# Stage ahead of a bidirectional GRU rebuilt: order decision on 128 partitions, some channel sums on TensorE, wider evacuations

**Profile.** How to read it: one execution, slowest core, us unless ns; L and a number is a source line. 1 busy time by engine, 2 the same in 40 slices (tenths; PEclk the granted TensorE clock), 3 DMA queues, 4 the chain that set the end, 5 groups by cost and what they waited for, 6 DMA issues and landing times.

```text
span 1705.5 us, 61621 instructions
## 1 busy us (share of the span) xinstructions
PE 1599.2 (94%) x21570; PEld 1208.7 (71%) x21570; DVE 1475.5 (87%) x9135; ACT 1163.8 (68%) x6271; POOL 57.2 (3%) x126
## 2 busy tenths in 40 slices
PE   3659999999999999999999999999999999999997
PEld 2437777777777777777777777777777777777775
DVE  7879999888888888888888888888888888888887
ACT  6736666666666666666666666666666666666666
POOL 5520000000000000000000000000000000000000
PEclk9755555555555555555555555555555555555555
DMA  5200000000000000000000000000000000000000
GB/s 169 75 7 11 12 15 12 13 13 12 15 12 15 12 15 12 14 12 12 14 12 9 13 13 12 15 11 14 13 13 13 13 13 12 15 12 14 12 13 16
DMA packets 40103, 31.05 MB, mean 18 GB/s; under 512 B 3448, under 2 KB 37624, under 8 KB 39800
## 3 DMA queue, kind: packets, MB, share of 16 engines
q1 hardware_dynamic: 39800, 27.13, 5.4%
HBM read 18.73 MB, written 8.39 MB: 16 GB/s over the span
## 4 chain that ended last, share of the span: by engine, by line
DVE 70%; ACT 21%; issue 7%; PE 1%; DMA 0%; SPq 0%; POOL 0%; DVEq 0%; ACTq 0%; POOLq 0%
DVE state L897 30%; ACT drive L504 20%; DVE bank L886 17%; DVE halves L906 12%; DVE big L878 3%; DVE seq L862 2%; DVE stats L734 1%; DVE xin L878 1%; DVE weighted L760 1%; DVE drive L913 1%; DVE moments L739 0%; DMA gamma_row<-in_gamma 0%; PE bank L600 0%; PE bank L547 0%; PE bank L551 0%
## 5 line engine op out<-in xcount | busy, mean ns | idle before, releaser
L600 PEld LDWEIGHTS bank<-halves,wsplit 128*128 128x128 f16 x18432 | 647.7, 105 | 395.2 <-DVE halves L906 283.0
L600 PE MATMUL bank<-halves,wsplit 128*128 128x16 f16 x18432 | 834.8, 181 | 39.3 <-DVE halves L906 35.8
L897 DVE TENSOR_TENSOR_SCAN state<-gain,drive 128x48 f32<-128x48 f32 x2048 | 526.9, 257 | 164.8 <-ACT drive L504 5.8
L600 PE MATMUL bank<-seq,wcomb 128*128 128x128 f32 x1536 | 593.1, 483 | 0.0
L504 ACT ACTIVATE drive<-bank 128x16 f32<-128x16 f32 x2048 | 394.2, 192 | 267.9 <-DVE bank L886 2.8
L498 ACT ACTIVATE rpair<-bank 128x16 f32<-128x16 f32 x2048 | 379.3, 185 | 226.4 <-PE bank L600 226.4
L886 DVE TENSOR_TENSOR_SCAN bank<-rpair,bank 128x32 f32<-128x32 f32 x2048 | 454.0, 222 | 3.7 <-ACT rpair L498 3.7
L906 DVE SCALAR_TENSOR_TENSOR halves<-state 128x32 f16<-128x32 f32 x2048 | 401.3, 196 | 35.5
L501 ACT ACTIVATE gain<-bank 128x16 f32<-128x16 f32 x2048 | 392.7, 192 | 0.0
L600 PEld LDWEIGHTS bank<-seq,wcomb 128*128 128x128 f32 x1536 | 386.2, 312 | 0.4 <-DVE seq L862 0.4
L913 DVE SCALAR_TENSOR_TENSOR drive<-gain,state 128x16 f32<-128x16 f32 x2046 | 366.0, 179 | 0.0
(11 more groups left out here) (115 smaller groups left out, 224.2 us busy)
## 6 DMA issues: line engine op xcount, KB each, us to landing
xin<-in_x SPq DMA_DIRECT2D x16, 512.0 KB, 3.5
big<-in_x SPq DMA_DIRECT2D x96, 64.0 KB
out<-big SPq DMA_DIRECT2D x96, 64.0 KB
xin<-in_x SPq DMA_DIRECT2D x32, 64.0 KB
out<-xin SPq DMA_DIRECT2D x32, 64.0 KB
wih<-in_wiht SPq DMA_DIRECT2D x2, 384.0 KB
con<-in_consts SPq DMA_DIRECT2D x1, 424.0 KB, 5.0
whh<-in_whht SPq DMA_DIRECT2D x2, 192.0 KB
```

The lines of the kernel that those rows point to most:

```text
L600: return nc.tensor.matmul(o, w, m, start=start, stop=True, skip_group_check=True)
L897: v.tensor_tensor_scan(state[:, d, ring, :], gain[:, e, cols], drive[:, e, cols], 0.0, ALU.mult, ALU.subtract).then_inc(state_ready[d], 1)
```

**Starting point.**

| | before |
|---|---|
| time, median of three runs | 1703.14 us |
| time of the profiled execution | 1707.31 us |
| span of the profiled execution | 1705.5 us |
| busy: PE / DVE / ACT / POOL | 1599.2 / 1475.5 / 1163.8 / 57.2 us |
| chain that ended last: DVE / ACT / issue / PE | 70% / 21% / 7% / 1% |
| mean granted TensorE clock (share of full speed) | 0.519 |

**Task.**

```python
# x: (16, 32, 32, 128) float32
mu = x.mean(-1, keepdims=True)
var = ((x - mu) ** 2).mean(-1, keepdims=True)
xn = (x - mu) / jnp.sqrt(var + 1e-05) * ln_gamma + ln_beta
gray = xn.mean(-1)[:, None]
gp = jnp.pad(gray, ((0, 0), (0, 0), (1, 1), (1, 1)), mode='reflect')
grad_h = jnp.abs(gp[:, :, :, 2:] - gp[:, :, :, :-2])
grad_v = jnp.abs(gp[:, :, 2:, :] - gp[:, :, :-2, :])
grad_h = _resize_linear_axis(grad_h, Hx, axis=2)      # 34 -> 32
grad_v = _resize_linear_axis(grad_v, Wx, axis=3)
grad_d = (grad_h + grad_v) * 0.5
grad_a = jnp.abs(grad_h - grad_v)
scores = jnp.concatenate([_avgpool3_mean(g) for g in (grad_h, grad_v, grad_d, grad_a)], axis=1)
h1 = jax.nn.relu(scores @ mlp_w1.T + mlp_b1)
idx = jnp.argmax(jax.nn.softmax(h1 @ mlp_w2.T + mlp_b2, axis=-1), axis=-1)
seq_h = xn.reshape(Bx, Hx * Wx, C)
seq_v = jnp.swapaxes(xn, 1, 2).reshape(Bx, Hx * Wx, C)
seq = jnp.where((idx == 1)[:, None, None], seq_v, seq_h)   # one order per image
z = seq @ in_w.T + in_b
yf = _gru_dir(z @ gru_wih_f.T + gru_bih_f, gru_whh_f, gru_bhh_f, False)   # 1024 steps, 128 units
yb = _gru_dir(z @ gru_wih_b.T + gru_bih_b, gru_whh_b, gru_bhh_b, True)
y = jnp.concatenate([yf, yb], axis=-1) @ out_w.T + out_b
return x + y.reshape(Bx, Hx, Wx, C)
```

**Modification.** The loops over images are written out  For 13 of the 16 images, three of the eight channel sums of a partition are taken by TensorE, as products of the evacuated `seq` with a column of ones. The two halves of an image go to one PSUM pair of 1,024 columns, and ACT evacuates it with one instruction in each order. The decision works on 128 partitions of 8 tokens: shifts, differences, resizing and pooling across partitions are products with constant matrices, and every partition computes the mask itself. The products of the input weights are spread over images 8 to 11, the norm of the recurrent weights and the folded bias over images 10 to 14, and the float16 split goes from POOL to ACT and DVE. Of the constants, the first 128 columns are loaded ahead of image 2, the rest with the parameters.

```diff
...
-    bank = [ctx.enter_context(nc.psum_tensor(f"bank{i}", [P, 512], F32)) for i in range(8)]
+    pair = [ctx.enter_context(nc.psum_tensor(f"bank{i}", [P, 1024], F32)) for i in range(4)]
+    bank = [pair[i // 2][:, 512 * (i % 2):512 * (i % 2 + 1)] for i in range(8)]
...
-        for dst, src in ((con[:, :], consts), (gb[:, 0:1], gamma), (gb[:, 1:2], beta),
+        for dst, src in ((con[:, 0:P], consts[:, 0:P]), (gb[:, 0:1], gamma), (gb[:, 1:2], beta),
...
+            (con[:, P:C_END], consts[:, P:C_END]),
...
-        w_all = whh[:, :, :].rearrange("p d n -> p (d n)")
-        parts = [wsplit[:, k].rearrange("p d n -> p (d n)") for k in range(3)]
-        g.wait_ge(square_set, 1)
-        link(g.tensor_scalar(w_all, w_all, sk[:, 0:1], None, ALU.mult))
-        link(g.tensor_copy(parts[0], w_all))
-        g.tensor_scalar(parts[2], parts[0], -1.0, None, ALU.mult)
-        g.tensor_tensor(parts[1], w_all, parts[0], ALU.subtract).then_inc(weights_set, 1)
...
+        def evacuate_rows(n):
+            act.wait_ge(xT_set, n + 1)
+            act.activation(seq[:, n, :].rearrange("c (p j) -> c p j", j=TPP),
+                           pair[n % 2][:, :].rearrange("c (j p) -> c p j", j=TPP),
+                           ACT.Identity, bias=gb[:, 1:2], scale=gb[:, 0:1]).then_inc(seq_set, 1)
+
+        def evacuate_columns(n):
+            act.activation(seq_v[:, n, :].rearrange("c (m j h) -> c j m h", m=WD // TPP, j=TPP),
+                           pair[n % 2][:, :].rearrange("c (j h m) -> c j m h", j=TPP, m=WD // TPP),
+                           ACT.Identity, bias=gb[:, 1:2], scale=gb[:, 0:1]).then_inc(seq_set, 1)
...
+        for n in range(B):
+            normalise(n)
+            if n > 0:
+                evacuate_rows(n - 1)
+            if n < B - 1:
+                deviation(n + 1)
+            if n > 0:
+                evacuate_columns(n - 1)
...
+        act.activation(parts[0], w_all, ACT.Identity, scale=sk[:, 0:1]).then_inc(high_set, 1)
+        act.activation(parts[2], w_all, ACT.Identity, scale=sk[:, 1:2]).then_inc(weights_set, 1)
...
+        def transposes(n):
+            pe.wait_ge(xhat_pool, n + 1)
+            pe.wait_ge(xhat_act, n + 1)
+            if n >= 2:
+                pe.wait_ge(seq_set, 2 * n - 2)
+            for j in range(TPP):
+                ins = nc.tensor.transpose(pair[n % 2][:, j * P:(j + 1) * P], xin[:, n % SLOTS, j, :], identity)
+            ins.then_inc(xT_set, 1)
+
+        def gray_columns(n):
+            pe.wait_ge(seq_set, 2 * n + 1)
+            tokens = seq[:, n, :].rearrange("c (p j) -> c p j", j=TPP)
+            for j in range(TPP - J_PE, TPP):
+                at = n * J_PE + j - (TPP - J_PE)
+                ins = one(bank[4][:, at:at + 1], tokens[:, :, j], ones[:, 0:1])
+            ins.then_inc(gray_mm, 1)
...
+        for n in range(B):
+            transposes(n)
...
+            if 2 <= n < N_PE + 2:
+                gray_columns(n - 2)
+            if n == 8:
+                pe.wait_ge(w_in, 16 * N_PARAM)
+            if 8 <= n < 12:
+                products((n - 8) // 2, n % 2)
...
         pe.wait_ge(gray_set, 1)
...
+        one(halo[:, 0, :], matrix(C_LEFT), gray[:, :, TPP])
+        one(halo[:, 0, :], matrix(C_LEFT_EDGE), gray[:, :, 2], start=False)
+        one(halo[:, 1, :], matrix(C_RIGHT), gray[:, :, 1])
+        one(halo[:, 1, :], matrix(C_RIGHT_EDGE), gray[:, :, TPP - 1], start=False).then_inc(halo_mm, 1)
+
+        pe.wait_ge(halo_set, 1)
+        one(across_v, matrix(C_DIFF), gray[:, :, :].rearrange("p b j -> p (b j)")).then_inc(diff_mm, 1)
+        pe.wait_ge(horiz_set, 1)
+        one(across_h, matrix(C_RESIZE), horiz.rearrange("p b j -> p (b j)")).then_inc(resize_mm, 1)
...
-        pe.wait_ge(weights_set, 1)
+        pe.wait_ge(weights_set, 2)
...
+            for j in range(TPP - J_PE if n < N_PE else TPP):
+                ins = v.scalar_tensor_tensor(out=weighted[:, j, :], in0=xin[:, n % SLOTS, j, :], scalar=1.0, in1=gamma_row[:, :],
+                                             op0=ALU.mult, op1=ALU.mult, accum_out=gray[:, n, 1 + j:2 + j])
...
+        for n in range(B):
+            if n < B - 1:
+                statistics(n + 1)
+            if n > 0:
+                gray_sums(n - 1)
+            if n < B - 1:
+                scales(n + 1)
...
+        link(v.tensor_tensor(across, gray[:, :, 2:TPP + 2], gray[:, :, 0:TPP], ALU.subtract))
+        absolute(horiz, across).then_inc(horiz_set, 1)
+        dve.wait_ge(diff_mm, 1)
+        link(v.tensor_copy(vert[:, :, :], bank[5][:, P:P + B * (TPP + 2)].rearrange("p (b j) -> p b j", b=B)))
+        absolute(vert, vert).then_inc(vert_set, 1)
+        dve.wait_ge(vert_set, 1)
+        for k in range(3):
+            tap = con[:, C_WEIGHTS + k * TPP:C_WEIGHTS + (k + 1) * TPP].unsqueeze(1).to_broadcast([P, B, TPP])
+            ins = v.tensor_tensor(taps[:, k], vert[:, :, k:k + TPP], tap, ALU.mult)
...
+        dve.wait_ge(high_set, 1)
+        v.scalar_tensor_tensor(out=wsplit[:, 1].rearrange("p d n -> p (d n)"), in0=whh[:, :, :].rearrange("p d n -> p (d n)"),
+                               scalar=sk[:, 0:1], in1=wsplit[:, 0].rearrange("p d n -> p (d n)"),
+                               op0=ALU.mult, op1=ALU.subtract).then_inc(weights_set, 1)
...
+        v.tensor_tensor(below[:, 0, :], lg[:, 0, :], lg[:, 1, :], ALU.is_lt)
+        link(v.tensor_tensor(below[:, 1, :], lg[:, 2, :], lg[:, 3, :], ALU.max))
+        link(v.tensor_tensor(below[:, 2, :], below[:, 1, :], lg[:, 1, :], ALU.is_le))
+        link(v.tensor_tensor(mask[:, :], below[:, 0, :], below[:, 2, :], ALU.mult))
...
```

More of the change, by code:

```diff
@@ L34 @@
 JA = 2
+J_PE = 3
+N_PE = 13
 BIG = 1.5 * 2.0 ** 12
-TINY = 3.0 * 2.0 ** -24
 NORM_MIN = 2.0 ** 5
@@ L51 @@
 C_IDENT = 0
[L52 to L61, removed]
+C_LEFT = C_IDENT + P
+C_LEFT_EDGE = C_LEFT + P
+C_RIGHT = C_LEFT_EDGE + P
+C_RIGHT_EDGE = C_RIGHT + P
+C_DIFF = C_RIGHT_EDGE + P
+C_RESIZE = C_DIFF + P
+C_WEIGHTS = C_RESIZE + P
+C_POOL = C_WEIGHTS + 3 * TPP
+C_IND = C_POOL + 3 * TPP * 4
 C_END = C_IND + 2 * P
@@ L70, in shape_constants @@
     t[:, C_IDENT:C_IDENT + P] = np.eye(P)
[L71 to L77, removed]
+    resize = np.zeros((H, H))
+    taps = np.zeros((WD, 3))
+    edge = np.full(H, 3.0)
+    edge[[0, H - 1]] = 2.0
     for i in range(H):
@@ L83, in shape_constants @@
             row = k - 1
+            taps[i, row - i + 1] += v
             row = -row if row < 0 else (2 * (H - 1) - row if row > H - 1 else row)
[L85 to L93, removed]
+            resize[row, i] += v
+    pool_h = resize @ edge
+    share = 1.0 / (9.0 * H * WD)
+    per_row = P // H
+    weights = t[:, C_WEIGHTS:C_WEIGHTS + 3 * TPP].reshape(P, 3, TPP)
+    pool = np.zeros((P, 3, TPP, 4))
+    for p in range(P):
+        h, k = divmod(p, per_row)
+        if k > 0:
+            t[p - 1, C_LEFT + p] = 1.0
+        else:
+            t[p, C_LEFT_EDGE + p] = 1.0
+        if k < per_row - 1:
+            t[p + 1, C_RIGHT + p] = 1.0
+        else:
+            t[p, C_RIGHT_EDGE + p] = 1.0
+        if 0 < h < H - 1:
+            t[p + per_row, C_DIFF + p] = 1.0 / C
+            t[p - per_row, C_DIFF + p] = -1.0 / C
+        for h2 in range(H):
+            t[p, C_RESIZE + h2 * per_row + k] = resize[h, h2] / C
+        for j in range(TPP):
+            w = k * TPP + j
+            weights[p, :, j] = taps[w]
+            pool[p, 0, j, 0] = pool_h[h] * edge[w] * share / C
+            pool[p, 1, j, 1] = edge[h] * pool_h[w] * share
+            pool[p, 0:2, j, 2] = 0.5 * pool[p, 0:2, j, 0:2].sum(-1)
+            pool[p, 2, j, 3] = edge[h] * edge[w] * share
+    t[:, C_WEIGHTS:C_WEIGHTS + 3 * TPP] = weights.reshape(P, 3 * TPP)
+    t[:, C_POOL:C_POOL + 3 * TPP * 4] = pool.reshape(P, 3 * TPP * 4)
     ind = t[:, C_IND:C_IND + 2 * P].reshape(P, TB, 2, B)
@@ L281, in _, with load_image @@
     def _(sp):
[L283 to L293, removed]
-        for dst, src in ((con[:, :], consts), (gb[:, 0:1], gamma), (gb[:, 1:2], beta),
+        def load_image(n):
+            if n >= SLOTS:
+                sp.wait_ge(gray_sum, n + (1 - SLOTS))
+                sp.wait_ge(xT_set, n + (1 - SLOTS))
+            sp.dma_start(xin[:, n % SLOTS].rearrange("p j c -> p (j c)"), x_part[n]).then_inc(x_in[n % SLOTS], 16)
+        load_image(0)
+        load_image(1)
+        for dst, src in ((con[:, 0:P], consts[:, 0:P]), (gb[:, 0:1], gamma), (gb[:, 1:2], beta),
                          (gamma_row[:, :], gamma.rearrange("c a -> a c").to_broadcast((P, C)))):
             sp.dma_start(dst, src).then_inc(first_in, 16)
-        load_image(0, 2, False)
-        load_image(0, 3, False)
+        load_image(2)
+        load_image(3)
         params = (
@@ L306, in _ @@
             (mlp1[:, :], w1t), (mlpb1[:, :], b1), (mlp2[:, :], w2t),
-            (mlpb2[:, :], b2.to_broadcast((B, 4))),
+            (mlpb2[:, :], b2.to_broadcast((P, 4))),
             (bih_col[:, :, :], bih), (bhh_col[:, :, :], bhh), (bias_col[:, 8:9], out_b),
```

(165 more changed lines are left out.)

215 lines of the change are left out of this document (84 added, 131 removed).

**Predicted.** The recurrence (1594 of 1705.5 us) was left unchanged; ahead of it DVE was taken to set the pace of image loop and decision. Loop 7, start 1 and decision 16 sum to 24 us: 1703 - 24 = 1679 us, range 1672 to 1688.

**Outcome.** Faster: a run takes 1.2% less time than it did.

The changed kernel took 1683.16 us, the median of four runs (1681.93 to 1683.98), beside 1703.65 us for the kernel before: ratio 0.9878, 95% interval 0.9861 to 0.9895. That is 20.5 us less, inside the range of the prediction (1672 to 1688) and 4.2 us above its forecast of 1679. Measured once more in a later session, the same kernel took 1679.40, 1681.14 and 1683.88 us beside 1705.24 us for the kernel before (ratio 0.9849, 0.9825 to 0.9873), which is 24.1 us less.

What follows compares the result with a forecast made beforehand.

Steps and rivals of the forecast that it cites:

- DVE's own decision work bounds the tail: Decision ahead of the recurrence: DVE's work on 32 partitions is the path; on 128 the tail takes 13 to 14 us, not 30.
- ACT limits once DVE is relieved, and the wide evacuations make up for it: Image loop: with DVE at some 3.3 us ACT limits; two evacuations instead of four take it from 4.2 to about 3.8 us.
- Three sums less on DVE, 1.1 us per image: Image loop: taking three of eight sums from DVE removes 3 x (297 + 80 ns) = 1.1 us per image, leaving some 3.3 us.
- 0.5 us per image, 7 us for the loop: Image loop: as transposes must wait for a whole image's evacuation, 0.5 us per image is credited, 14 x 0.5 = 7 us.
- 1 us from a shorter load of constants at the start: Start of the kernel: the shorter constants load ahead of image 0 gives about 1 us.
- The recurrence unchanged: Recurrence: 1594 of 1705.5 us, code and shapes not touched, PE clock already at half speed, so left unchanged.
- The other side: Recurrence: a step 2% longer through other buffer addresses or instruction loading costs 32 us, giving 1711 us; slower 0.02.

**Why the prediction was right in its time, and where its steps failed.**

The prediction was 1679 us (1672 to 1688), by 16 us from the decision at the end of the stage ahead of the recurrence (the prephase), 7 from the loop over the images and 1 from an earlier start; measured were 1683.16 us, 20.5 us less than before, and 24.1 us less in a second session.

**The main cause.** VectorE (DVE) paced most of the prephase, before and after, and the change took work from it: DVE was busy 22.7 of the 28.75 us of the old tail (from the last normalised image to the recurrence's first input product), and the new tail takes 13.92 us; an image takes 3.67 instead of 4.52 us in the loop. Beside this, a block of products on TensorE that had stopped the loop was spread. The first input product starts at 85.06 us instead of 112.78, 27.7 us earlier. In one account from single profiles, each part counted after the one above it is undone:

| part | us | shown by |
|---|---|---|
| decision on 128 instead of 32 partitions, pooling on TensorE | 10.0 | with the old decision put back alone: tail 23.89 instead of 13.92 us |
| rest of the tail, weight preparation moved among it | 4.9 | tail of before 28.75, with only the decision undone 23.89; at least 3.0 of it are DVE operations that ran slowly beside POOL (GpSimd) |
| three of eight sums to TensorE | 5.4 | with all sums back on DVE the last image is normalised at 76.59 instead of 71.14 us (73.03 in a second profile, which makes 3.6) |
| input products spread over four images | 4.8 | with sums, evacuations and block undone the last image is normalised at 81.43, with the sums alone undone at 76.59 us; one distance between images of 9.5 instead of 4.3 us |
| wide evacuations alone | 0 | with evacuations of 512 columns again the last image is normalised at 71.01 us, and the kernel takes 1680.78 us in all |
| rest of the loop and the start | 2.6 | what remains to before's 84.03 us; a DVE wait of 2.2 us in 14 images, gone with the written-out loops, fits most of it |

The first two parts depend on the order in which they are counted: with the weight split alone back on POOL beside the new decision the tail was 14.89 us, so there the split costs 1.0 us and not up to 4.9.

**DVE's own decision work bounds the tail: right, and the term of 16 us nearly so (14.8), though a third of it had another cause.** The prediction held that DVE's operations on 32 partitions are the path and shrink on 128. The reduction over 32x1536 elements took 2.70 us and the three weightings ahead of it 3.3 us; a step over 128x128 elements takes 0.29 us, and the tail came out at 13.92 us, as forecast (13 to 14). But the estimate laid all on DVE's narrow chain. With the old decision put back alone only 10.0 us were lost, and 4.6 of these are the reduction and the weightings, which went to TensorE. Part of the rest is that POOL's split of the weights ran beside the old chain and lengthened it: the three weightings took 3.32 us beside it and 1.89 us without it. The step also set the end of normalisation at ACT's 81.45 us, while POOL ended its share at 84.03, and the start of the recurrence at the bias products (111.42) instead of the first input product (112.78); the two errors cancel but for 1.2 us (30.0 for 28.75).

**"ACT limits once DVE is relieved, and the wide evacuations make up for it": wrong.** The trace counts an ACT instruction as busy for 0.77 us where the next one starts after 0.66, so summed busy times (4.2 us per image) overstate what the engine needs. The row from which the prediction started said so too: ACT busy 19.3 us in five images is 3.86 us per image. With the narrow evacuations put back ACT runs back to back in 3.61 us per image, and DVE's 3.67 us still rules. The wide evacuations gave ACT slack that nothing used.

**Three sums less on DVE, 1.1 us per image: over-counted in the same way.** The prediction added 297 ns for a sum and 80 ns for its read-out and came to 3.3 us of DVE per image. In the trace of before a sum starts 0.21 us after the one ahead of it, with the read-out beside it:

```profile
15.76 0.28 DVE L760 SCALAR_TENSOR_TENSOR weighted<-xin,gamma_row 128x128 f32<-128x128 f32 x1
15.97 0.08 DVE L760 DVE_READ_ACCUMULATOR weighted<-xin,gamma_row 128x1 f32 x1
15.97 0.28 DVE L760 SCALAR_TENSOR_TENSOR weighted<-xin,gamma_row 128x128 f32<-128x128 f32 x1
```

With all sums back on DVE the distance between images rose from 3.67 to 4.30 us: three sums are worth 0.63 us.

**0.5 us per image, 7 us for the loop: too small, and it left out the block of products.** The undisturbed distance between images fell from 4.52 to 3.67 us, 0.85 us. And the stretch from which the pace was read, 12.67 to 35.27 us, ends before the block of 10 us on TensorE that held the loop up by some 4 us between 49.42 and 57.87 us. Against this, the faster loop began to wait for its loads (3.1 us), which the prediction did not foresee. The last image was normalised 12.9 us earlier (11.0 in the second profile) where 8 were credited for loop and start. That the sum fell so near is in part luck: the loop gave about 5 us more than credited, and the recurrence took about 4 back in the first pair of profiles.

**1 us from a shorter load of constants at the start: not shown.** The third image's statistics start at 12.59 us before and, in seven profiles of kernels with the shorter load, anywhere between 11.80 and 12.93 us.

**The recurrence unchanged: right to within 1 to 4 us, and open there.** In the one profile of before it took, from the first input product to the end, 1592.7 us, in seven of the changed kernel and of variants of it 1593.4 to 1596.6 us. That is why 27.7 us in the prephase became 23.8 us in the two profiled spans, and 20.5 us between medians. The changed kernel itself showed 1596.6 and 1594.9 us in two profiles, so part of it is the difference between executions; whether the rest belongs to the change was not settled.

**The other side.** The warning was a recurrence step 2% longer (1711 us). It came out longer by 0.25% at most.

**What to carry to other kernels.**

Read the pace of an engine from the distance between the starts of its instructions in steady state, not from the sum of their busy times (here 0.66 us from start to start for an evacuation counted as 0.77 us on ACT, 0.21 us for a sum counted as 0.38 us on DVE), and read it over the whole loop, not over the stretch that looks clean. A chain of small steps on 32 partitions at the end of a stage is worth spreading over all 128, and a block of work put between two turns of a loop is worth spreading over several turns if the engine runs in order. Before an engine is relieved, look at which one is next: here ACT at 3.61 us, the loads, and TensorE while it had input products to do, all stood right behind DVE.

**What the runs showed of the hardware.**

Some DVE operations slow down beside POOL. With POOL scaling and splitting the weights in SBUF, a product over 32x256 elements took 1.48 us instead of 0.41, an absolute value over 32x512 took 1.19 instead of 0.68, and in the changed kernel with the split put back on POOL a subtraction over 128x64 took 0.66 instead of 0.23 us; a reduction with one input beside the same POOL instruction stayed at 0.26 us. Other operations with two inputs kept their time: a sum over 32x512 elements beside the scaling took 0.68 us, as without POOL. The Trainium skill, page "SBUF — State Buffer", section "Who interferes with whom", says that a DVE instruction with two SBUF inputs contends with a GpSimd instruction that reads SBUF, while one with at most one input, outside the 2-port modes, does not; the slowed operations agree with this. The section "SBUF: two separate sides" of the same page calls the shared port pair a lock that the one who starts first holds for the whole instruction while the other fully blocks. Here the trace differs, as far as POOL's rough spans can tell: beside a POOL instruction of 2.19 us one DVE operation that started after it lost 0.43 us (0.76 instead of 0.33), and the three two-input products after it kept their 0.69 us.
